# Filler products in the weight folds, an earlier second input block, another bank for the last queries and a new order of work

## The chip, the cores and the metric

The kernel runs on one core of a Trainium2 chip. The metric is the device time of one execution in microseconds (us). The core has five engines with queues of their own: TensorE (PE, matrix products and transposes; its weight loads are listed as PEld), VectorE (DVE), ScalarE (ACT), GpSimd (POOL) and SyncE (SP, which here only issues DMAs). Engines wait for one another on semaphores, and each works through its own instructions in order.

## The reference

One decoder layer with three sublayers, each followed by a layer normalisation: x = LN(x + f(x)). The input x and the context are 16 sequences of 128 positions and 128 channels, fp32.

```
# 1: attention, 16 heads of 8 channels
q_in = x Wq^T + bq;  Q = [q_in, conv3(q_in)] qproj^T        (K likewise, V = x Wv^T + bv)
tau   = sigmoid(conv1(gelu(depthwise_conv3(x))))            # per head and position
delta = sigmoid(conv1(gelu(depthwise_conv3(x))))
attn  = softmax(Q K^T / sqrt(8) * tau + delta);  x = LN(x + (attn V) Wo^T + bo)
# 2: matrix LSTM, 4 heads of 32 channels, q = x, k = v = context
ig, fg = gates([x, ctx, ctx]);  C = (q k^T / sqrt(32)) * exp(log decay + ig - row maximum), lower triangle
x = LN(x + headnorm(C / max(|sum C|, exp(-row maximum)) v) * (1 + w))
# 3: feed-forward: x and the weight rounded in blocks of 32 to a 6-bit float grid, one product plus bias
x = LN(x + FFN(x))
```

## The kernel before

The program has a hand-written stream for each engine; buffers are guarded by explicit semaphores.

**Head.** SP, ScalarE and GpSimd issue the loads (L236 to L250, L467 to L475, L288 to L293). TensorE turns the two projection weights pq and pk (L694 to L698), turns the first of four x blocks (`x_turn(0)`, four sequences each), and folds the convolution weights into them (`fold_conv`, L686). It then turns the tau and delta weights (L704 to L706), folds the query and key weights (L710), and sums the biases (L714, L715); only then come `x_turn(1)`, `x_turn(2)` and `x_turn(3)`. The turned blocks alternate between banks 0 and 2 of the eight PSUM banks, so the fourth waits until ScalarE has copied the second out (L679). ScalarE copies the first block (`x_copy`, L481), makes the middle taps of the depthwise convolutions (L491), copies the two folded weights (L537), then copies the other three blocks. VectorE copies the turned and folded weights (L1043, L1047) and adds the outer taps (L1031, L1032).

**Projections.** For each block c of four sequences `project(c, 1)` gives keys and `project(c, 0)` queries (L721 to L735, 512 columns, three taps each). Queries of blocks 0 and 2 go to bank 4, those of blocks 1 and 3 to bank 2; ScalarE copies them (L524) and GpSimd corrects the ends (`trim_ends`, L387). Between them stand the tau and delta products (`heads`, L737) and `delta_turn`.

**The ordered part.** All that follows is written in one list, `WHEN` (L39): for each named step and each of its places a slot number from 0 to 588. Each engine walks through the slots and runs the steps that are its own, so the list sets the order on each engine, while the waits set the times. Each of 16 sequences n has: `km` (GpSimd masks the keys per head, L367), `A` (four products of scores into banks 0 to 3, L846), `max` (VectorE, row maxima of the four banks, L1122), `split` (GpSimd splits the maxima in three bf16 parts, L354 to L357), `mt` and `mte` (TensorE turns them, ScalarE copies), `B` (the scores transposed, less the maxima, into the same four banks, L855 and L860), `exp` (ScalarE, L606), and `pv0` or `pv1` (the values, 64 small products into bank 4, L874). So A, max, B and exp of successive sequences share the four banks. `A` of sequence 0 waits for all four copies of queries (L838).

Per block of four sequences there are `V` and `Ve` (values, bank 6), `cT`, `cTe`, `gc`, `gcE` (the context and its gates, bank 6), `qm` (VectorE's masked queries, with the last gating in front for block 3), `xa` (GpSimd adds the output bias to x, L417) and `xm`. Per pair of sequences there is the long chain of the attention output, both later sublayers and the output: `rec, am, y1, ad1, r1, x1, x1T, gates, gab, l1, lf, F, g, gT, scan, spread, mask, dec, qk, c0, c1, hT, hTe, bk, hn, hq, vs, rh, t, z2, bn2, r2, qa, qb, xdT, xdTe, ffn, ad3, r3, yo, out`. Their small products share banks 5, 6 and 7. `spread` sends the gate sums through a scratch in DRAM to all partitions (L256, L260), and `out` issues the store, both from SP.

Of the kernel before, what the change touches and what calls it, by code (L numbers as in the profile page):

```python
# [12 lines left out]
P = 128  # L13
B = 16
# [11 lines left out]
CB = 4  # L26
NC = B // CB
CT = CB * S
G = 4
HG = H // G  # L30
PAIRS = B // 2
# [12 lines left out]
    mt=(12, 35, 51, 70, 87, 106, 133, 179, 188, 243, 252, 306, 320, 355, 383, 407),  # L44
    mte=(14, 38, 61, 72, 92, 122, 142, 182, 190, 248, 261, 309, 324, 359, 390, 424),
    B=(21, 42, 60, 82, 100, 128, 152, 194, 215, 245, 276, 310, 340, 364, 395, 423),
    exp=(25, 46, 66, 86, 108, 134, 157, 199, 223, 254, 283, 316, 345, 369, 403, 429),
    pad=(24, 33, 55, 57, 59, 111, 114, 159, 178, 214, 231, 262, 295, 329, 392, 409),
    am=(62, 103, 158, 220, 277, 344, 397, 468),
    y1=(65, 112, 160, 227, 282, 346, 402, 471),  # L50
    r1=(74, 118, 169, 238, 293, 360, 408, 479),
    x1=(78, 121, 175, 242, 301, 367, 420, 484),
    x1T=(79, 123, 186, 258, 305, 375, 433, 488),
    x1Te=(80, 124, 189, 259, 308, 386, 435, 491),
    gates=(88, 127, 198, 274, 318, 391, 439, 494),
    gab=(89, 129, 202, 278, 321, 394, 440, 495),
    l1=(90, 131, 204, 280, 328, 398, 450, 497),
    lf=(93, 137, 209, 287, 354, 399, 455, 500),
    F=(94, 138, 213, 290, 356, 406, 459, 502),
    g=(104, 139, 219, 294, 368, 410, 462, 503),  # L60
    gT=(107, 140, 221, 296, 371, 412, 483, 504),
    scan=(110, 141, 225, 298, 373, 415, 485, 506),
    spread=(113, 145, 228, 303, 376, 417, 489, 511),
# [20 lines left out]
    Ve=(17, 39, 50, 102),  # L84
    cT=(19, 41, 56, 109),
    cTe=(23, 44, 63, 116),
    gc=(26, 45, 68, 156),
    gcE=(28, 47, 71, 167),
    ct=(31, 154, 176, 281),
    qm=(1, 22, 29, 81),  # L90
    dec0=(144, 177, 263, 332, 419, 443, 516, 532),
    dec1=(148, 184, 267, 338, 425, 453, 518, 538),
    c0=(155, 200, 273, 349, 432, 456, 517, 539),
    c1=(153, 195, 270, 342, 430, 458, 522, 542),
    hT=(162, 203, 284, 362, 436, 467, 526, 545),
    hTe=(166, 218, 291, 366, 441, 472, 529, 549),
    bk=(170, 224, 307, 372, 445, 474, 530, 552),
    xa=(10, 64, 105, 205),
    xm=(20, 85, 125, 249),
    rec=(58, 99, 150, 216, 272, 341, 393, 461),  # L100
    pv0=(36, 75, 119, 174, 240, 299, 358, 413),
    pv1=(52, 95, 146, 206, 268, 335, 384, 452),
    ad1=(69, 115, 163, 234, 286, 351, 405, 476),
    x1m=(98, 165, 222, 275, 350, 431, 454, 521),
    qk=(149, 192, 265, 331, 428, 447, 515, 534),
    ad3=(256, 327, 426, 480, 531, 564, 576, 585),
    yo=(319, 387, 442, 519, 554, 570, 581, 587),
    mask=(130, 171, 251, 323, 414, 438, 507, 528),
    gel=(4,),
    h3=(5,),  # L110
    h3e=(9,),
    dt3=(16,),
    ede=(18,),
# [4 lines left out]
def decoder_kernel(nc, x, ctx, Wq_w, Wq_b, Wk_w, Wk_b, Wv_w, Wv_b, convq_w, convq_b, convk_w, convk_b,  # L118
# [3 lines left out]
    with ExitStack() as stack:  # L122
# [336 lines left out]
        def _(act):  # L459
# [53 lines left out]
            def key_query(c, n):  # L513
# [159 lines left out]
        def _(pe):  # L673
            mm = nc.tensor.matmul
# [579 lines left out]
```

## Time and profile before

| | |
|---|---|
| executions timed | 243.86 and 242.06 us, median 242.96 us |
| profiled execution | 241.09 us |
| its span, first to last instruction | 239.4 us |
| mean granted TensorE clock | 0.899 |
| busy: PE, DVE, ACT, POOL | 181.9, 160.2, 148.5, 116.9 us |
| instructions | 6385 |

The span is the time between the first and the last instruction in the profiled execution; the execution itself is 1.7 us longer. A line of the timeline gives the start, the duration of a run of like instructions of one source line, the engine, the line, the operation, what it writes and reads, the shape and the count (x8), and in brackets the engine's idle time before it and what ended that. An fp32 product is listed as two instructions (two passes), an fp32 transpose as one. A line may be split where another instruction lies between.

### The profile page before, as it was taken

The numbers are of one execution on the slowest core, as the hardware profiler recorded it, in microseconds if no ns is written. First come the engines' busy times: TensorE is split into PE (matmuls) and PEld (weight loads), VectorE is DVE, ScalarE is ACT, GpSimd is POOL, SyncE is SP. The second block draws the span as 40 slices with busy tenths as digits, with TensorE's granted clock in tenths as the row PEclk, the third lists the DMA queues.
The fourth block names the chain that finished last, engine by engine and source line by source line (L and its number), as shares of the span: only waits on it lengthen the run. The fifth ranks groups of instructions, "written<-read, shape, count | busy, mean of one in ns | idle before, by whom it ended". The sixth has DMA issues, their size and how long they took to land.

```text
span 239.4 us, 6385 instructions
## 1 busy us (share of the span) xinstructions
PE 181.9 (76%) x2215; PEld 116.3 (49%) x2215; DVE 160.2 (67%) x430; ACT 148.5 (62%) x435; POOL 116.9 (49%) x235
## 2 busy tenths in 40 slices
PE   2899999897998878798778769698877873575041
PEld 0764444345666555565555546365554652353030
DVE  1489698759554766547889795487876468485950
ACT  0759789458357555758556873846789755545331
POOL 8893122046645283285485482644282521644451
PEclk9999999999999999799999997889999798557555
DMA  6970000000000002200002002000203002200001
GB/s 167 206 186 3 1 1 1 0 3 0 3 3 0 3 3 88 79 14 4 3 5 90 0 3 91 1 4 0 99 16 110 26 3 83 96 23 3 22 22 44
DMA packets 10830, 9.02 MB, mean 38 GB/s; under 512 B 2328, under 2 KB 9728, under 8 KB 10800
## 3 DMA queue, kind: packets, MB, share of 16 engines
q1 hardware_dynamic: 9552, 8.23, 11.3%
q0 software_dynamic: 256, 0.21, 0.7%
q8 instruction: 19, 0.31, 0.5%
q10 hardware_dynamic: 992, 0.17, 0.4%
q14 instruction: 11, 0.09, 0.1%
HBM read 7.53 MB, written 1.08 MB: 36 GB/s over the span
## 4 chain that ended last, share of the span: by engine, by line
PE 51%; DVE 21%; ACT 12%; issue 11%; DMA 2%; POOL 1%; SPq 1%; ACTq 0%; DVEq 0%; POOLq 0%
PE bank L874 9%; PE bank L846 8%; DVE nm L1122 7%; PE bank L734 6%; ACT u L606 5%; PE bank L855 5%; PE bank L924 4%; PE bank L985 2%; PE bank L742 2%; PE bank L1000 2%; DVE x L1215 2%; DMA xt<-in_x_dram 2%; DVE cc L1170 2%; ACT u L491 2%; PE bank L860 1%
## 5 line engine op out<-in xcount | busy, mean ns | idle before, releaser
L1122 DVE TENSOR_REDUCE nm<-bank 128x4 f32<-128x512 f32 x64 | 39.7, 682 | 16.4 <-PE bank L846 16.4
L606 ACT ACTIVATE u<-bank 128x512 f32<-128x512 f32 x64 | 33.0, 602 | 8.9 <-PE bank L860 8.9
L846 PE MATMUL bank<-km,Q 32*128 32x512 f32 x128 | 19.6, 680 | 5.3 <-ACT u L606 4.0
L734 PE MATMUL bank<-xTp,wT 128*128 128x512 f32 x48 | 22.0, 599 | 0.0
L367 POOL TENSOR_TENSOR km<-K,own 128x512 f32<-128x512 f32 x16 | 17.1, 1070 | 9.9 <-PE bank L846 9.0
L598 ACT ACTIVATE dec<-u,g 128x128 f32<-128x128 f32 x64 | 20.0, 393 | 0.5 <-POOL u L431 0.4
L874 PE MATMUL bank<-u,vp 128*32 128x128 f32 x512 | 19.3, 297 | 0.4 <-ACT u L606 0.4
L855 PE MATMUL bank<-Qm,K 32*128 32x512 f32 x128 | 18.2, 639 | 1.3 <-DVE nm L1122 0.6
L874 PE MATMUL bank<-u,ep 128*32 128x128 f32 x512 | 17.6, 281 | 0.0
L874 PEld LDWEIGHTS bank<-u,vp 128*32 128x32 f32 x512 | 14.4, 119 | 5.7 <-issue 4.3
L354 POOL CAST nmt<-nm 128x16 bf16<-128x16 f32 x16 | 3.5, 222 | 26.5 <-issue 22.8
L437 POOL TENSOR_TENSOR hw<-hw,lnw 128x256 f32<-128x256 f32 x8 | 5.9, 739 | 20.7 <-DVE hw L1193 20.6
L874 PEld LDWEIGHTS bank<-u,ep 128*32 128x32 f32 x512 | 15.1, 115 | 0.2
L1170 DVE SCALAR_TENSOR_TENSOR cc<-bank,dec 128x512 f32<-128x512 f32 x16 | 10.6, 682 | 6.8 <-PE bank L924 6.8
L1031 DVE SCALAR_TENSOR_TENSOR u<-xTp,dw,u 128x512 f32<-128x512 f32 x16 | 12.0, 753 | 3.9 <-ACT u L491 3.9
L562 ACT ACTIVATE sq<-y 128x128 f32<-128x128 f32 x32 | 9.6, 304 | 7.9 <-DVE y L1200 6.1
L454 POOL TENSOR_SCALAR yo<-y,rs 128x128 f32<-128x128 f32 x16 | 9.5, 603 | 9.3 <-ACT rs L566 5.1
L924 PE MATMUL bank<-x1Tm,cT 64*128 64x256 f32 x64 | 12.3, 517 | 2.1 <-ACT nmT L589 1.0
L1032 DVE SCALAR_TENSOR_TENSOR u<-xTp,dw,u 128x512 f32<-128x512 f32 x16 | 12.9, 807 | 0.6
L734 PEld LDWEIGHTS bank<-xTp,wT 128*128 128x128 f32 x48 | 8.5, 189 | 9.3 <-issue 9.3
L612 ACT ACTIVATE rden<-bank 128x256 f32<-128x256 f32 x8 | 3.1, 383 | 16.0 <-PE bank L874 16.0
L425 POOL TENSOR_TENSOR x1Tm<-x1T,half 128x512 f32<-128x512 f32 x8 | 8.3, 1039 | 7.1 <-PE bank L924 6.6
(234 smaller groups left out, 440.7 us busy)
## 6 DMA issues: line engine op xcount, KB each, us to landing
u<-gate_sums SPq DMA_DIRECT2D x8, 512.0 KB, 3.5
xt<-in_x_dram SPq DMA_DIRECT2D x4, 256.0 KB, 4.8
cin<-in_ctx_dram SPq DMA_DIRECT2D x4, 256.0 KB, 5.3
out_dram<-yo SPq DMA_DIRECT2D x8, 128.0 KB, 1.8
cq<-in_L_attn_convq_w_dram SPq DMA_DIRECT2D x1, 192.0 KB, 2.5
ck<-in_L_attn_convk_w_dram SPq DMA_DIRECT2D x1, 192.0 KB, 4.6
pq<-in_L_attn_qproj_w_dram SPq DMA_DIRECT2D x1, 128.0 KB, 2.1
pk<-in_L_attn_kproj_w_dram SPq DMA_DIRECT2D x1, 128.0 KB, 2.6
```

The source lines that it names most:

```text
L367: nc.gpsimd.tensor_tensor(km[:, n % 2], K[:, n, :].unsqueeze(1).to_broadcast([P, HG, S]), own[:].unsqueeze(2).to_broadcast([P, HG, S]), AL ...
L598: ins = nc.scalar.activation(dec[:, i, v, h, :], gsum[:, p % 2, NH * v + 2 * i + h, :], ACT.Exp, bias=g[:, p % 2, v, 2 * i + h:2 * i + h + 1])
L606: nc.scalar.activation(prob[:, gg].rearrange("p i s -> p (i s)"), ps[gg][:], ACT.Exp, scale=0.5 * float(DK) ** -0.5).then_inc(exps, 1)
L734: ins = mm(ps[bank][:], wT[:, n, k, :], xTp[:, CB * c:CB * (c + 1), k:k + S], start=(k == 0), stop=(k == TAPS - 1))
L846: mm(ps[gg][:].rearrange("p (i s) -> p i s", i=HG), Q[r, n, :], km[r, n % 2], start=True, stop=True).then_inc(a_ready, 1)
L855: mm(ps[gg][:].rearrange("p (i s) -> p i s", i=HG), K[r, n, :], Qm[r, :, n, :], start=True, stop=False)
L874: ins = mm(ps[4][32 * j:32 * (j + 1), o:o + S], src[:, n % RING, w:w + 32], prob[:, j, t, :], start=(t == 0 and n % 2 == 0 and k == 0), st ...
L924: ins = mm(ps[(7, 5)[i]][:, 2 * S * v:2 * S * (v + 1)], cT[r, 2 * p + v, :], x1Tm[r, v].rearrange("p h s -> p (h s)"), start=True, stop=True)
L1031: link(nc.vector.scalar_tensor_tensor(o, xTp[:, cs, 0:S], dw[:, n, j, 0:1], o, ALU.mult, ALU.add))
L1032: nc.vector.scalar_tensor_tensor(o, xTp[:, cs, 2:S + 2], dw[:, n, j, 2:3], o, ALU.mult, ALU.add).then_inc(conv, 1)
L1122: nc.vector.tensor_reduce(nm[:, n % 2, HG * gg:HG * (gg + 1)], ps[gg][:].rearrange("p (h s) -> p h s", h=HG), AX_X, ALU.max, negate=True). ...
L1170: nc.vector.scalar_tensor_tensor(cc[:, i].rearrange("p v h s -> p (v h s)"), ps[(7, 5)[i]][:], float(DH) ** -0.5, dec[:, i].rearrange("p v ...
```

## The change

TensorE gets products that nothing reads: `keep_busy(count)` multiplies the identity with itself into bank 1, twice before pq is turned, once after pq, twice after pk, and twice after the second x block. `x_turn(1)` moves from behind the bias sums to behind the second `fold_conv`, and ScalarE's `x_copy(1)` in front of the two weight copies. The banks of the queries are exchanged: blocks 0 and 2 go to bank 2, blocks 1 and 3 to bank 4. The first product into bank 2 must then wait for all x copies, and `A` of sequence 0 waits for three copies of queries in place of four. The constant `HB` is added and not used. All lines of `WHEN` but a few get other slot numbers; shown are the ones that the prediction speaks of.

```diff
 WHEN = dict(
-    km=(0, 2, 15, 34, 40, 54, 77, 97, 136, 161, 211, 235, 285, 288, 334, 353),
-    A=(3, 7, 32, 49, 73, 91, 117, 143, 164, 181, 232, 260, 292, 325, 352, 379),
-    max=(6, 11, 37, 53, 76, 96, 120, 147, 172, 187, 236, 266, 302, 333, 357, 385),
-    split=(8, 27, 43, 67, 83, 101, 126, 151, 183, 229, 247, 271, 311, 347, 365, 396),
+    km=(0, 3, 7, 15, 44, 53, 74, 109, 139, 152, 216, 225, 283, 289, 321, 335),
+    A=(2, 11, 34, 49, 69, 91, 115, 144, 169, 181, 233, 259, 292, 328, 355, 385),
+    max=(5, 14, 36, 52, 73, 96, 118, 151, 174, 187, 238, 264, 301, 334, 363, 390),
+    split=(10, 28, 39, 59, 83, 100, 128, 156, 182, 210, 249, 294, 313, 341, 371, 396),
...
-    V=(13, 30, 48, 84),
+    V=(16, 35, 48, 106),
-    cT=(19, 41, 56, 109),
+    cT=(21, 40, 55, 132),
-    gcE=(28, 47, 71, 167),
+    gcE=(30, 47, 92, 172),
-    qm=(1, 22, 29, 81),
+    qm=(9, 22, 57, 89),
-    xa=(10, 64, 105, 205),
-    xm=(20, 85, 125, 249),
+    xa=(1, 8, 54, 77),
+    xm=(65, 70, 140, 247),
-    gab=(89, 129, 202, 278, 321, 394, 440, 495),
+    gab=(88, 127, 201, 275, 324, 394, 440, 494),
-    r3=(312, 382, 437, 499, 551, 566, 578, 586),
-    out=(389, 427, 448, 523, 558, 575, 584, 588),
+    r3=(267, 336, 452, 492, 549, 566, 578, 586),
+    out=(279, 351, 463, 505, 558, 575, 584, 588),
-    yo=(319, 387, 442, 519, 554, 570, 581, 587),
+    yo=(270, 345, 456, 495, 553, 570, 581, 587),
...
@@ scalar
-                    nc.scalar.activation(qf[:, c % 2], ps[4 - 2 * (c % 2)][:].rearrange("p (b s) -> p b s", b=CB),
+                    nc.scalar.activation(qf[:, c % 2], ps[2 + 2 * (c % 2)][:].rearrange("p (b s) -> p b s", b=CB),
...
             middle_taps(0)
+            x_copy(1)
             for n in range(2):
...
-            x_copy(1)
             x_copy(2)
@@ tensor
+            def keep_busy(count):
+
+                for _ in range(count):
+                    mm(ps[1][:, 0:P], ident[:], ident[:], start=True, stop=True)
+
+            keep_busy(2)
             for n, w in enumerate((pq, pk)):
...
                 ins.then_inc(ab_ps, 1)
+                keep_busy(1 + n)
             x_turn(0)
             fold_conv(0)
             fold_conv(1)
+            x_turn(1)
+            keep_busy(2)
             pe.wait_ge(w_t, 16 * 4)
...
             ins.then_inc(w_ps, 1)
-            x_turn(1)
             x_turn(2)
...
                     pe.wait_ge(m_sb, 2)
-                elif c == 1:
+                elif c >= 2:
+                    pe.wait_ge(read, c - 1)
+                if c == 1 or n == 0:
                     pe.wait_ge(xT_sb, NC)
-                else:
-                    pe.wait_ge(read, c - 1)
                 pe.wait_ge(xT_sb, c + 1)
-                bank = (4 - 2 * (c % 2), 3 - 2 * (c % 2))[n]
+                bank = (2 + 2 * (c % 2), 3 - 2 * (c % 2))[n]
...
                     pe.wait_ge(k_ev, NC)
-                    pe.wait_ge(q_ev, NC)
+                    pe.wait_ge(q_ev, NC - 1)
```

In each engine's order the changes that the prediction follows are these. GpSimd began with `km.1 split.0 xa.0 km.2 pad.0 split.1` and now begins with `xa.0 km.1 km.2 xa.1 split.0 km.3 pad.0 split.1`. TensorE had `gc.0 V.1 A.2 mt.1 pv0.0 cT.1 B.1` and now has `gc.0 mt.1 A.2 V.1 pv0.0 cT.1 B.1`. VectorE had `qm.0 max.0 max.1` and `max.4 qm.3 xm.1 gab.0 lf.0 max.5`, and now has `max.0 qm.0 max.1` and `max.4 gab.0 qm.3 gcE.2 lf.0 max.5`. ScalarE had `x1Te.6 r3.2 hTe.4 dec0.5` and now has `x1Te.6 hTe.4 dec0.5`, with `r3.2` behind `dec1.5`. SP had `spread.3 spread.4 out.0 spread.5 out.1` and now has `out.0 spread.3 out.1 spread.4 spread.5`.

## Rows read from the trace of the kernel before

**Rows 1.** The page's chain of waits: shares of the span by engine.

```profile
PE 51%; DVE 21%; ACT 12%; issue 11%; DMA 2%; POOL 1%; SPq 1%; ACTq 0%; DVEq 0%; POOLq 0%
```

**Rows 2.** Busy time by stage: stretch, length, PE, PEld, DVE, ACT, POOL, clock, DMA.

```profile
16.00:47.00 31.00, 30.49 (x124) 13.66 (x124) 26.36 (x48) 25.30 (x50) 7.94 (x12) 1.00 0.01 1
```

**Rows 3.** Timeline of the head: start, duration, engine, line, work [idle before, releaser].

```profile
3.08 0.66 PE L697 MATMUL bank<-ident,pq 128*128 128x128 f32 x2 [3.08 <-DMA pq<-in_L_attn_qproj_w_dram]
4.38 0.69 PE L697 MATMUL bank<-ident,pk 128*128 128x128 f32 x2 [0.64 <-DMA pk<-in_L_attn_kproj_w_dram]
6.46 1.12 PE L681 MATMUL bank<-ident,xt 128*128 128x128 f32 x4 [1.38 <-DMA xt<-in_x_dram]
...
8.64 1.49 PE L691 MATMUL bank<-abT,ck 128*128 128x128 f32 x6
...
14.78 1.07 PE L681 MATMUL bank<-ident,xt 128*128 128x128 f32 x8
16.66 5.32 PE L734 MATMUL bank<-xTp,wT 128*128 128x512 f32 x12
16.86 0.60 ACT L481 ACTIVATE xTp<-bank 128x512 f32<-128x512 f32 x1 [0.32 <-PE bank L681]
...
25.60 0.30 PEld L776 LDWEIGHTS bank<-woC,cols 128*128 128x128 f32 x2 [0.91 <-ACT wdC L551]
```

**Rows 4.** Timeline from the first key mask to the first exponentials.

```profile
40.31 1.54 POOL L367 TENSOR_TENSOR km<-K,own 128x512 f32<-128x512 f32 x1
...
47.68 0.21 POOL L387 TENSOR_TENSOR qf<-qf,bsum 128x8 f32<-128x8 f32 x1 [4.55 <-ACT qf L524]
47.81 1.14 PE L846 MATMUL bank<-km,Q 32*128 32x512 f32 x8 [1.05 <-issue]
47.84 1.03 POOL L367 TENSOR_TENSOR km<-K,own 128x512 f32<-128x512 f32 x1
49.07 2.48 DVE L1122 TENSOR_REDUCE nm<-bank 128x4 f32<-128x512 f32 x4 [2.73 <-PE bank L846]
51.69 0.20 POOL L354 CAST nmt<-nm 128x16 bf16<-128x16 f32 x1 [2.82 <-DVE nm L1122]
52.80 0.23 PE L889 MATMUL bank<-identb,nmt 128*128 128x128 bf16 x1
52.82 1.27 POOL L417 TENSOR_TENSOR xt<-xt,orow 128x512 f32<-128x512 f32 x1
57.05 2.06 ACT L606 ACTIVATE u<-bank 128x512 f32<-128x512 f32 x4
```

**Rows 5.** Timeline of TensorE from the second V to the second product B.

```profile
58.54 1.16 PE L896 MATMUL bank<-wvT,xTp 128*128 128x128 f32 x8 [0.36 <-DVE gc L1092]
59.63 1.14 PE L846 MATMUL bank<-km,Q 32*128 32x512 f32 x8
60.86 1.08 PE L874 MATMUL bank<-u,vp 128*32 128x128 f32 x32
...
63.46 1.14 PE L855 MATMUL bank<-Qm,K 32*128 32x512 f32 x8
```

**Rows 6.** Timeline of VectorE between the fifth and the sixth maxima.

```profile
78.44 0.68 DVE L1037 SCALAR_TENSOR_TENSOR Q<-th,qf 128x512 f32<-128x512 f32 x1
79.16 1.68 DVE L1099 TENSOR_SCALAR Qm<-Q,own 128x512 f32<-128x512 f32 x4
81.54 0.17 DVE L1133 TENSOR_TENSOR gb<-bank,gc 128x16 f32<-128x16 f32 x1
...
83.53 2.48 DVE L1122 TENSOR_REDUCE nm<-bank 128x4 f32<-128x512 f32 x4 [0.78 <-PE bank L846]
```

**Rows 7.** Timeline of ScalarE in the tail, around r3.2 and hTe.4.

```profile
185.41 0.30 ACT L562 ACTIVATE sq<-y 128x128 f32<-128x128 f32 x1
...
186.56 0.37 ACT L649 ACTIVATE hT<-bank 128x256 f32<-128x256 f32 x1
```

**Rows 8.** Busy time in one stretch at half the granted clock, columns as above.

```profile
98.94:102.35 3.41, 3.41 (x64) 2.96 (x64) 2.48 (x4) 1.40 (x5) 0.32 (x2) 0.50 0.43 153
```

More of the change, by code:

```diff
@@ L30 @@
 HG = H // G
+HB = G // 2
 PAIRS = B // 2
@@ L46 @@
[L46 to L53, printed above, removed]
@@ L54 @@
-    x1Te=(80, 124, 189, 259, 308, 386, 435, 491),
-    gates=(88, 127, 198, 274, 318, 391, 439, 494),
-    gab=(89, 129, 202, 278, 321, 394, 440, 495),
[L57 to L63, printed above, removed]
@@ L98 @@
-    xa=(10, 64, 105, 205),
-    xm=(20, 85, 125, 249),
[L100 to L106, printed above, removed]
-    yo=(319, 387, 442, 519, 554, 570, 581, 587),
-    mask=(130, 171, 251, 323, 414, 438, 507, 528),
+    km=(0, 3, 7, 15, 44, 53, 74, 109, 139, 152, 216, 225, 283, 289, 321, 335),
@@ new lines @@
+    A=(2, 11, 34, 49, 69, 91, 115, 144, 169, 181, 233, 259, 292, 328, 355, 385),
+    max=(5, 14, 36, 52, 73, 96, 118, 151, 174, 187, 238, 264, 301, 334, 363, 390),
+    split=(10, 28, 39, 59, 83, 100, 128, 156, 182, 210, 249, 294, 313, 341, 371, 396),
+    mt=(13, 31, 56, 79, 97, 113, 137, 177, 188, 241, 254, 310, 323, 352, 391, 410),
+    mte=(17, 33, 60, 80, 101, 120, 142, 184, 190, 243, 258, 314, 331, 357, 397, 412),
+    B=(23, 41, 58, 82, 99, 126, 157, 195, 215, 246, 273, 312, 342, 370, 395, 422),
@@ new lines @@
+    exp=(26, 46, 64, 86, 107, 134, 163, 200, 223, 251, 282, 319, 346, 374, 404, 429),
+    pad=(25, 29, 32, 43, 67, 104, 112, 143, 160, 186, 219, 286, 304, 330, 361, 372),
+    am=(63, 102, 161, 221, 276, 347, 398, 465),
+    y1=(66, 111, 167, 228, 281, 349, 403, 469),
+    r1=(71, 116, 175, 239, 291, 359, 420, 478),
+    x1=(75, 119, 176, 240, 298, 365, 423, 481),
+    x1T=(78, 121, 189, 257, 306, 381, 433, 488),
+    x1Te=(81, 122, 191, 260, 309, 388, 435, 491),
+    gates=(85, 125, 199, 272, 322, 392, 437, 493),
@@ new lines @@
+    gab=(88, 127, 201, 275, 324, 394, 440, 494),
+    l1=(90, 129, 209, 278, 338, 400, 446, 497),
+    lf=(93, 130, 212, 287, 358, 405, 449, 500),
+    F=(94, 136, 214, 290, 367, 409, 458, 502),
+    g=(103, 138, 220, 293, 373, 411, 461, 506),
+    gT=(105, 141, 222, 295, 377, 414, 483, 507),
+    scan=(108, 146, 226, 299, 379, 416, 485, 509),
+    spread=(110, 147, 229, 302, 382, 418, 489, 514),
+    nGT=(131, 179, 242, 318, 441, 462, 496, 513),
+    d=(135, 185, 250, 320, 443, 468, 498, 515),
@@ new lines @@
+    em=(148, 218, 303, 354, 447, 472, 503, 541),
+    hn=(180, 231, 311, 380, 450, 476, 533, 552),
+    hq=(183, 235, 315, 384, 455, 484, 536, 554),
+    vs=(194, 244, 317, 387, 457, 487, 539, 555),
+    rh=(197, 248, 327, 399, 466, 499, 544, 559),
+    t=(198, 252, 340, 401, 470, 512, 546, 560),
+    z2=(202, 255, 350, 408, 473, 516, 548, 563),
+    bn2=(207, 261, 360, 417, 482, 522, 557, 568),
+    r2=(211, 274, 364, 419, 486, 524, 561, 571),
+    qa=(213, 280, 369, 425, 490, 525, 562, 573),
@@ new lines @@
+    qb=(227, 288, 375, 444, 501, 535, 565, 577),
+    x2b=(230, 316, 406, 428, 504, 556, 567, 579),
+    xdT=(232, 305, 383, 459, 508, 540, 569, 580),
+    xdTe=(234, 308, 386, 464, 511, 543, 572, 582),
+    ffn=(253, 326, 421, 477, 527, 551, 574, 583),
+    r3=(267, 336, 452, 492, 549, 566, 578, 586),
+    out=(279, 351, 463, 505, 558, 575, 584, 588),
+    V=(16, 35, 48, 106),
+    Ve=(19, 38, 50, 124),
+    cT=(21, 40, 55, 132),
+    cTe=(24, 42, 76, 145),
+    gc=(27, 45, 87, 165),
+    gcE=(30, 47, 92, 172),
@@ new lines @@
+    ct=(62, 133, 300, 376),
+    qm=(9, 22, 57, 89),
+    dec0=(149, 171, 262, 332, 413, 439, 517, 532),
+    dec1=(154, 192, 265, 339, 426, 448, 520, 537),
+    c0=(155, 203, 271, 348, 432, 454, 519, 538),
+    c1=(159, 196, 268, 344, 430, 453, 523, 542),
+    hT=(162, 204, 284, 366, 436, 467, 526, 545),
+    hTe=(168, 208, 296, 368, 438, 471, 529, 547),
+    bk=(178, 224, 307, 378, 442, 474, 530, 550),
+    xa=(1, 8, 54, 77),
+    xm=(65, 70, 140, 247),
+    rec=(61, 98, 158, 217, 269, 343, 393, 460),
@@ L109 @@
+    pv0=(37, 72, 117, 173, 237, 297, 362, 415),
+    pv1=(51, 95, 153, 206, 266, 337, 389, 451),
+    ad1=(68, 114, 170, 236, 285, 353, 407, 475),
+    x1m=(84, 164, 205, 277, 356, 431, 479, 521),
+    qk=(150, 193, 263, 333, 427, 445, 518, 534),
+    ad3=(256, 329, 424, 480, 531, 564, 576, 585),
+    yo=(270, 345, 456, 495, 553, 570, 581, 587),
+    mask=(123, 166, 245, 325, 402, 434, 510, 528),
     gel=(4,),
[L110 to L113, printed above, removed]
+    h3=(6,),
+    h3e=(12,),
@@ L114 @@
+    dt3=(18,),
+    ede=(20,),
 )
```

30 lines of the change are left out of this document (removed).

## The prediction

> **What bounds the kernel now.** I read the chain of waits first, then busy time by stage, then the order of work in three places that the diff touches. The chain is TensorE for half of the span, and no DMA to speak of [rows 1]. In the stage from 16 to 47 us TensorE is busy 30.49 of 31.00 us [rows 2]: projections and heads in a row, so whatever moves their first product moves the whole stage. After it come 16 blocks that share the four score banks: product A, maxima on VectorE, product B, exponentials on ScalarE, then the next A. A takes 1.14, the maxima 2.48, B 1.14 and a tail, the exponentials 2.06 us [rows 4, 5], one after another, and what stands between these in an engine's order delays it only when it is longer than the step that it stands beside.
>
> The readers should see in the head that TensorE waits for data three times before 6.46 us, that the same 128-column transposes take 1.12 us for four at 6.46 and 1.07 us for eight at 14.78, and that six passes at 8.64 still take 1.49 us [rows 3]. The granted clock reads 1.00 in the stage of rows 2; up to 10 us the durations say the lower of the two levels (1.2 GHz), by 14.8 us the upper (2.4 GHz). What the engine did before it rose was the folds, without a gap.
>
> **Fillers.** A filler is an fp32 product of 128 columns, two passes. At the lower level a pass is 1.49 / 6 = 0.25 us with its drain, about 0.21 us in a stream [rows 3]. The first two (four passes, 0.85 us) start when the identity is there, at about 3.05 us, and put the transposes of pq from 3.08 to 3.9; the next (0.43) ends at about 5.0, which pushes the transposes of pk from 4.38 to 5.0; the last two (0.85) end at about 6.5. The first x block is what the engine waits for at 6.46 [rows 3], so these five cost between 0 and 0.2 us; I take 0. The Trainium skill (TensorE: Matmul & The Clock Gate, Part 1) says that the default is the lower rate, that sustained products lift it, and that the point where this happens varies from run to run; Part 4 says that transposes do not count as busy in the same way. The trace agrees as far as it goes: the transposes up to 7.5 us ran slowly and the rise came after real products.
>
> If the fillers lift the clock before 6.46, the four transposes save up to 0.45 us and the path behind them (ScalarE's copy, VectorE's taps, the copies of the folded weights, the query weights' fold L710) comes that much earlier; if not, nothing. The last two fillers and the second x block stand between the folds, which end at 10.13 (8.64 + 1.49), and the turn of the tau and delta weights. At the upper level they are 8 passes of 0.107 us (half of the lower level's 0.213; 1.07 / 8 at 14.78 is a little more for its drain) [rows 3], 0.86 us, of which the waits for small weights and for VectorE's copies take some. L710 moves between -0.2 (all of the clock's gain, less what fills) and +0.4 us (half of 0.86 uncovered); I take +0.2.
>
> **Second x block and its copy.** Removed from between the weight sums and the third block: four transposes (0.43 us) and, more, the round trip to ScalarE: the last block's transposes begin only at 16.19 (16.66 less 0.47) after its copy. Now blocks three and four are turned back to back, 0.86 us after about 14.98. The projection starts at about 15.85 instead of 16.66 [rows 3]: 0.8 us, bounds 0.6 and 1.2 by where L710 falls. ScalarE copies the last block by 16.8 instead of 17.46, 0.65 us earlier, bounds 0.5 and 1.0; its gelus and weight copies release TensorE at 25.60 after an idle 0.91 [rows 3], so the smaller figure passes. I take **0.75 us** for the stage's end.
>
> **Last queries in bank 4.** The first product A waits at 47.81 for the copy of the last queries, idle 1.05 [rows 4]. With that wait gone it starts at about 46.0: 0.75 from above and about 1.05 from the wait. The new extra wait (projection of queries, block 0, for all four x copies) is hidden: that projection is the second half of the 5.32 us at 16.66 [rows 3] and so begins near 18.5, and the last copy ends by 16.8; without that cover it would hold TensorE for what is missing.
>
> **Where that goes.** GpSimd, not TensorE, takes it. Before, GpSimd trims the last queries at 47.68, masks one block's keys (1.03), and is then idle 2.82 us until the maxima are there, and splits them at 51.69; xa comes after [rows 4]. The new order puts xa.0, km.1, km.2 and xa.1 ahead of split.0: 1.27 + 1.03 + 1.03 + 1.27 us and four hand-overs of 0.08, 4.9 us. The trim, which still needs the query copy, ends at 47.89 - 0.75 = 47.14; split.0 then starts at about 52.05, 0.35 us **later** than before although the maxima end near 49.8. Behind split.0 on TensorE wait, in order, the transpose of the maxima (52.80), V.0, dt3, cT.0 and B.0, and behind V.0 on ScalarE its copy, the table load and the first exponentials at 57.05 [rows 4]. All of these come about 0.35 us later. Bounds: -0.1 (head gain 1.2) and +0.85 (a masking step stretched to 1.54, as at 40.31 beside VectorE's work, in place of 1.03) [rows 4].
>
> On that stretch: VectorE now runs qm.0 (1.68 us for such a four) in the same time as km.2 and xa.1, where before they were apart. The Trainium skill (SBUF — State Buffer, Who interferes with whom) says that the two engines share a port pair as an exclusive lock, so the later one blocks for a whole instruction. By that rule split.0 would come later by the rest of an instruction each time; the masking step at 40.31 agrees in sign.
>
> **The blocks behind it.** A.2 before waited for V.1 (58.54, 1.16 us) until 59.63, although the exponentials had ended at 59.11 (57.05 + 2.06). Now V.1 follows A.2: it saves 0.37 there. But the shadow of the maxima (2.48 us and two hand-overs) was full already: values 60.86, cT.1, then B.1 at 63.46 with no slack [rows 5]. V.1 in the same shadow adds its streaming time, 8 x 0.107 = 0.86 us, less the transpose of maxima that left (0.16): B.1 about 0.65 late. Sum up to B.1: +0.35 - 0.37 + 0.65 = +0.65.
>
> Next, VectorE: before, the last gating and its four masked queries (0.68 + 1.68) ran at 78.44 while the gate products were on their way, and gab.0 followed at 81.54 [rows 6]. Now gab.0 stands ahead of them and waits for those products; the 2.36 us and the sums of gcE.2 (about 0.35) come after it, and max.5 after those. gab.0 comes at about 81.2 (81.54 + 0.65, less about 0.95 for xm.1, which filled the time before it and left), max.5 at 81.2 + 0.37 + 2.36 + 0.35 + 0.2 = 84.5 instead of 83.53: +1.0, of which 0.65 came in; own cost 0.35. From there to block 15 the moves I could follow exchange places within shadows (V.3 and cT.3, hT.0 before gc.3, xdT.0 before A.10, r3.0 and r3.1 in ScalarE's idle time before rec): 0, bounds -1.5 and +1.0, the size of one stretch at the lower clock below.
>
> **Tail.** Its order is nearly unchanged. r3.2 (five operations from 185.41) no longer stands before hTe.4, which starts at 186.56 right behind it [rows 7]; part of these 1.15 us is wait for its product anyway: -0.4, bounds -0.8 and 0.
>
> **Queues passed.** SP's out.0 and out.1 now stand ahead of spread.3 and spread.4, so a late yo.0 or yo.1 would hold back a spread of gate sums, the mask and the decays of that pair; r3.0 and r3.1 move ahead too, so I take 0. On GpSimd yo.0 stands ahead of km.12, pad.11 and split.11 and waits there for r3.0; the keys are wanted only one block later, so 0 again, and up to 1 us (inside the bound above) if r3.0 is late.
>
> **Sum.** +0.65 + 0.35 + 0 - 0.4 = +0.6 us. The profiled execution took 241.09 us (span 239.4), so 241.7; the middle of the three executions shown is 242.06, which gives 242.7, and the median of the runs shown (242.96) is higher still. I forecast **242.2**, between the two, with 240.7 to 243.7 as this case's own range, chance 0.50: no change that can be told. A measurement of this kernel tells about 2%, 4.9 us: 238.1 and 247.8 are the limits.
>
> **Rivals.** *The head gain goes through* (0.22): if GpSimd's four steps fit before the maxima, the head's 0.75 passes in place of the +0.35: 242.2 - 1.1 = 241.1, and 240.6 at the head's upper bound of 1.2. For it: TensorE bounds the stage before. Against it: the 4.9 us above.
>
> *The order saves in every block* (0.13): if each of 16 blocks loses a wait like A.2's 0.37, that is 5.9 us less: 236.3. For it: the free share of issue in the chain, 11% [rows 1]. Against: three places followed closely give one saving and two losses.
>
> *GpSimd slows the loop* (0.15): split, masks and x sums now meet VectorE's SBUF work. Decides when xa.0 to xa.1 take over 5.5 us: each further 0.1 is lost in the first exponentials. With 1.3 us there, and one more stretch of values at the lower clock, where 64 passes took 3.41 us [rows 8] against 1.9 at 60.86 [rows 5], 1.5 us: 245.0; about half of this case lies above 245, a third above 247.8.
>
> That the fillers do not lift the clock is inside the forecast, for it changes 0.2 to 0.4 us.
>
> **Range and chances.** 238.0 to 245.8 leaves out most of the third case's lower half and the last case's upper part, together 0.2. Faster by over 2%: 0.13 and 0.02 for a second case that meets a saving of the third, 0.15. Slower: 0.06. Within: 0.79.
>
> **What would show it.** After: L681 for the first block shorter than 1.12 us if the fillers work; the first L734 near 15.85; the first L846 near 46.0; the first split (L354) at 52.0 and not at 49.9; the first exponentials at 57.4; B.1 near 64.1; max.5 near 84.6. I am wrong if split.0 starts with the maxima, or if the gain or loss up to max.5 is not passed on to the end.

## The result and the profile after

The changed kernel is **slower: 1.0175 of the time of the kernel before, 95% interval 1.0124 to 1.0226** (medians 248.6 us over 27 runs and 244.45 us over 26). Timed once more beside later experiments it was at 1.0266 (1.0191 to 1.034). The prediction said 242.2 us and no difference. The profiled execution took 248.86 us (span 247.1) against 241.09 (239.4); it lies in the upper half of the changed kernel's times, so only places are read from it, and the ratios given here compare the faster executions of each kernel alone.

In this profile the head did what the forecast said. TensorE's timeline of the kernel after (start, duration, engine, line, work, idle before and releaser), to be held against [rows 3, 4]:

```profile
6.57 0.66 PE L682 MATMUL bank<-ident,xt 128*128 128x128 f32 x4 [0.39 <-DMA xt<-in_x_dram]
...
15.76 1.45 PE L743 MATMUL bank<-xTp,wT 128*128 128x512 f32 x3
...
45.84 1.14 PE L855 MATMUL bank<-km,Q 32*128 32x512 f32 x8
```

The first block's transposes take 0.66 us where they took 1.12, the projection starts at 15.76 instead of 16.66, and the first product A at 45.84 instead of 47.81, with no wait in front. What follows is new. The same timeline, all engines, a few lines of 46 to 68 us:

```profile
46.99 1.27 POOL L418 TENSOR_TENSOR xt<-xt,orow 128x512 f32<-128x512 f32 x1
47.13 2.48 DVE L1131 TENSOR_REDUCE nm<-bank 128x4 f32<-128x512 f32 x4 [3.22 <-PE bank L855]
...
48.33 2.16 POOL L368 TENSOR_TENSOR km<-K,own 128x512 f32<-128x512 f32 x2
49.53 3.44 DVE L1108 TENSOR_SCALAR Qm<-Q,own 128x512 f32<-128x512 f32 x4
...
50.33 1.14 PE L855 MATMUL bank<-km,Q 32*128 32x512 f32 x8
...
50.57 1.33 POOL L418 TENSOR_TENSOR xt<-xt,orow 128x512 f32<-128x512 f32 x1
51.96 0.27 POOL L355 CAST nmt<-nm 128x16 bf16<-128x16 f32 x1
...
53.38 0.23 PE L898 MATMUL bank<-identb,nmt 128*128 128x128 bf16 x1 [1.91 <-POOL nmt L358]
...
56.38 2.09 PE L864 MATMUL bank<-Qm,K 32*128 32x512 f32 x8
...
58.83 1.88 PE L916 MATMUL bank<-wgc,cT 128*128 128x12 f32 x8
59.02 2.06 ACT L607 ACTIVATE u<-bank 128x512 f32<-128x512 f32 x4 [1.34 <-PE bank L869]
...
61.23 2.09 PE L855 MATMUL bank<-km,Q 32*128 32x512 f32 x8 [0.40 <-ACT u L607]
63.25 1.81 PE L905 MATMUL bank<-wvT,xTp 128*128 128x128 f32 x8
...
67.45 1.14 PE L864 MATMUL bank<-Qm,K 32*128 32x512 f32 x8
```

GpSimd works through xa.0, km.1, km.2 and xa.1 and splits the first maxima at 51.96, where the forecast had it. But A.1 is over at 51.47, and TensorE stands **idle for 1.91 us** until the transposes of the maxima. From 54.4 its work takes twice as long: product B 2.09 instead of 1.14 [rows 5], A.2 2.09, V.1 1.81. The granted clock by stage (stretch, length, busy time of PE, PEld, DVE, ACT, POOL, then the clock) says the same:

```profile
47.00:60.00 13.00, 9.68 (x72) 5.36 (x72) 9.82 (x16) 7.08 (x15) 9.07 (x19) 0.78 0.00 1
54.40:64.60 10.20, 9.23 (x54) 5.51 (x53) 3.99 (x10) 5.26 (x10) 2.80 (x11) 0.50 0.00 0
```

B.1 comes at 67.45 instead of 63.46 [rows 5], 4.0 us late, and this shift stands unchanged up to the sixth maxima (87.53 against 83.53 in [rows 6]). In the second profile of the changed kernel the wait is the same (1.90 us) and the lower clock falls on 59.5 to 66.3 us; B.1 is at 67.53.

In block 6, where the kernel before had its own stretch at the lower clock [rows 8], 1.6 us come back. The rest is lost in blocks 11, 12 and 15. The shift grows from 2.7 us (B.10) to 5.75 (B.12), and to 7.0 at the last exponentials, which end at 191.81 instead of 184.80. Gates of pair 4 and A.13, kernel after:

```profile
153.35 0.17 PE L974 MATMUL bank<-ident,nG 8*128 8x8 f32 x1
153.35 0.84 DVE L1192 TENSOR_TENSOR n<-n 128x8 f32<-128x8 f32 x1
154.22 0.42 DVE L1195 TENSOR_REDUCE n<-hq 128x8 f32<-128x256 f32 x1
...
154.67 0.75 DVE L1196 TENSOR_TENSOR n<-n 128x8 f32<-128x8 f32 x1
155.35 0.15 DVE L1171 TENSOR_TENSOR dd<-bank,fs 128x8 f32<-128x8 f32 x1
...
155.86 0.58 PE L958 MATMUL bank<-wgx,x1T 128*128 128x8 f32 x4 [2.33 <-DVE dd L1171]
...
158.29 2.09 PE L855 MATMUL bank<-km,Q 32*128 32x512 f32 x8
```

The new order has vs.2 (L1195, L1196) ahead of d.3 (L1171) on VectorE. The products for d.3 are there at 153.5, but d.3 runs at 155.35, behind vs.2. The gates wait 2.33 us for it, behind them stands A.13, which in its turn runs at half the clock, 2.09 us. In the kernel before, the same gates waited 0.74 us:

```profile
150.71 0.58 PE L949 MATMUL bank<-wgx,x1T 128*128 128x8 f32 x4 [0.74 <-DVE dd L1162]
```

### The profile page after: what moved, and what is told of

It reads as the page before. It is cut to its first block, busy times and chain, and to the rows that moved or that the text cites. A ratio compares the mean times of both kernels' runs of the same rounds, so it can differ in the third digit from the quotient of the medians.

```text
span 247.1 us, 6415 instructions
## 1 busy us (share of the span) xinstructions
PE 188.5 (76%) x2229; PEld 121.6 (49%) x2229; DVE 162.6 (66%) x430; ACT 148.8 (60%) x435; POOL 115.7 (47%) x235
## 4 chain that ended last, share of the span: by engine, by line
PE 46%; DVE 19%; issue 13%; ACT 13%; POOL 3%; DMA 2%; ACTq 2%; DVEq 0%; POOLq 0%
PE bank L883 8%; PE bank L855 7%; PE bank L864 5%; DVE nm L1131 5%; ACT u L607 4%; PE bank L933 4%; DMA d2b<-in_L_attn_del_b_dram 2%; ACT u L492 2%; PE bank L994 2%; PE bank L743 2%; PE bank L1009 2%; DVE cc L1179 2%; DVE x L1224 2%; PE bank L958 2%; PE bank L984 2%
## 5 line engine op out<-in xcount | busy, mean ns | idle before, releaser
L855 PE MATMUL bank<-km,Q 32*128 32x512 f32 x128 | 20.8, 720 | 4.8 <-ACT u L607 4.8
L864 PE MATMUL bank<-Qm,K 32*128 32x512 f32 x128 | 19.2, 670 | 1.4 <-DVE nm L1131 1.2
L432 POOL TENSOR_SCALAR_AFFINE_SELECT u<-u 128x1024 f32<-128x1024 f32 x8 | 8.8, 1096 | 9.9 <-DMA u<-gate_sums 9.3
L492 ACT ACTIVATE u<-xTp,db,dw 128x512 f32<-128x512 f32 x16 | 11.7, 804 | 0.1
```

Source lines behind the costliest of these rows:

```text
L492: nc.scalar.activation(u[:, c % 2, n, j, :].rearrange("p (b s) -> p b s", b=CB), xTp[:, CB * c:CB * (c + 1), 1:S + 1], ACT.Identity, bias= ...
L855: mm(ps[gg][:].rearrange("p (i s) -> p i s", i=HG), Q[r, n, :], km[r, n % 2], start=True, stop=True).then_inc(a_ready, 1)
L864: mm(ps[gg][:].rearrange("p (i s) -> p i s", i=HG), K[r, n, :], Qm[r, :, n, :], start=True, stop=False)
```

## Experiments

**Theory:** GpSimd's x sums (`xa`) ahead of the first split leave TensorE idle, its clock falls, and that is the loss. **Rival 1:** the rest of the new order, at full clock. **Rival 2:** bank 4, through the early first A. **Rival 3:** the fillers and the early x block. **Rival 4:** VectorE and GpSimd in each other's way, and V.1 in the shadow of the maxima. **Rival 5** came with the second group: the head's fillers are worth more than forecast. Ratios are to the kernel before, run in turn with each group; the groups are 1 to 4, 5 to 7 with 16, 8 to 11, 12 to 15, and 17 with 18.

**1. The order of before** in the changed kernel (fillers, x block and bank 4 stay).

```diff
-WHEN = dict( ... )   # the new order
+WHEN = dict( ... )   # the order of the kernel before
```

> Changed kernel (fillers, early second x block, bank 4) with the order table of the kernel before. Theory (GpSimd's x sums ahead of the first split leave TensorE idle for 1.9 us, and the granted clock then falls for 10 us): the split follows the first maxima at about 49.9, TensorE's longest idle time between 46 and 54 is under 1.0 us, no lower-clock stretch there, the first exponentials at about 56, and a time of 0.990 to 1.000 of the kernel before. Rival 1 (it is the rest of the new order, at full clock): the same time, 0.990 to 1.000, so this run does not part it from the theory. Rival 2 (the early first product A makes the gap by itself): a lower-clock stretch near 54 stays and the ratio is 1.010 to 1.020. Rival 3 (the fillers and the early x block cost it): ratio 1.010 to 1.020 with no stretch near 54.

Measured: **0.9907** (0.9861 to 0.9954). The clock stays at 1.00 from 47 to 65 us, and the first exponentials are at 55.95. Everything but the order is a gain of about 1%; rivals 2 and 3 are out.

**2. The new order alone** in the kernel before.

```diff
-WHEN = dict( ... )   # the order of the kernel before
+WHEN = dict( ... )   # the new order
```

> Kernel before with the new order table alone: no fillers, the x block late, the last queries in bank 2, so the first product A at 47.8. Theory: the trim comes at 47.7, GpSimd's four steps end at 52.6, the transposes of maxima at about 53.7, behind an A.1 that ends near 53.0, so TensorE's idle time there is under 1.2 us, the lower-clock stretch near 54 is missing or short, and the ratio to the kernel before is 1.000 to 1.010. Rival 1 (the rest of the new order): 1.012 to 1.025, without a stretch near 54. Rivals 2 and 3 (bank 4, head): 0.995 to 1.005.

Measured: 1.0387 (1.0277 to 1.0497), outside every forecast. TensorE's head in this run:

```profile
8.58 1.49 PE L691 MATMUL bank<-abT,ck 128*128 128x128 f32 x6
11.21 0.45 PE L704 MATMUL bank<-ident,td 32*128 32x32 f32 x2 [1.14 <-DMA d2b<-in_L_attn_del_b_dram]
...
18.40 2.96 PE L681 MATMUL bank<-ident,xt 128*128 128x128 f32 x12
```

The row of the kernel before that answers to the second of these:

```profile
10.51 0.42 PE L704 MATMUL bank<-ident,td 32*128 32x32 f32 x2 [0.38 <-DMA d2b<-in_L_attn_del_b_dram]
```

TensorE waits 1.14 us for the del bias in place of 0.38. Behind that the products stay slow: twelve transposes take 2.96 us where eight took 1.07 [rows 3], and the first A is at 52.38 instead of 47.81. So part of this ratio belongs to the head (see 8).

**3. The x sums late**, the one thing moved back.

```diff
-    xa=(1, 8, 54, 77),
+    xa=(10, 43, 54, 77),
```

> Changed kernel with one thing moved back: the first two of GpSimd's x sums (xa.0, xa.1) stand behind the first split and behind pad.3 again. Theory: the first split at about 49.6, the transposes of maxima right behind A.1 at about 51.5 with under 0.5 us idle, no lower-clock stretch between 50 and 64, product B.0 1.14 us long, B.1 at 62.0 to 63.5, ratio to the kernel before 0.990 to 1.003. Rival 1 (the rest of the new order): B.1 as early, but the ratio stays at 1.010 to 1.020. Rivals 2 and 3: the stretch or the ratio stays, 1.010 to 1.020.

Measured: 1.0037 (0.9984 to 1.009). The wait behind A.1 is gone (transposes at 52.09). A stretch of 3.4 us at the lower clock came at 58.9 all the same, so B.1 was at 64.85, later than forecast; and the ratio stays 1.3% above experiment 1. The x sums are a large part, not all.

**4. TensorE kept busy** behind A.1, order unchanged.

```diff
                 if (n := turn(slot, "mt")) is not None:
+                    if n == 0:
+                        pe.wait_ge(q_ev, NC)
+                        for _ in range(8):
+                            mm(ps[4][:, 0:P], ident[:], ident[:], start=True, stop=True)
                     pe.wait_ge(msplit, n + 1)
```

> Changed kernel, order and all, with eight 128-column fp32 products into bank 4 that nothing reads between A.1 and the first transposes of maxima, so that TensorE works where it stood idle for 1.91 us. Theory (the clock, not the late split itself, is most of the loss): granted clock 1.00 from 47 to 60, B.0 1.14 us, gate products 1.06 us, first exponentials at 57.4 to 57.9, B.1 at 64.3 to 65.3 instead of 67.45, ratio to the kernel before 1.003 to 1.011. Rival 4 (VectorE and GpSimd in each other's way, and V.1 in the shadow of the maxima, at any clock): B.1 at 66.5 or later although the clock stays up, ratio 1.014 to 1.022.

Measured: 1.0112 (1.0023 to 1.0201). TensorE in that run:

```profile
51.99 2.05 PE L898 MATMUL bank<-ident 128*128 128x128 f32 x16
53.98 0.23 PE L902 MATMUL bank<-identb,nmt 128*128 128x128 bf16 x1
...
56.49 1.14 PE L864 MATMUL bank<-Qm,K 32*128 32x512 f32 x8
...
60.33 1.14 PE L855 MATMUL bank<-km,Q 32*128 32x512 f32 x8 [0.40 <-ACT u L607]
61.40 1.16 PE L909 MATMUL bank<-wvT,xTp 128*128 128x128 f32 x8
...
64.96 1.14 PE L864 MATMUL bank<-Qm,K 32*128 32x512 f32 x8
```

The split is as late as in the changed kernel, but the products keep their 1.14 us and B.1 is at 64.96, 2.5 us earlier (3.1 us earlier if both are counted from their first A, here at 46.44). The clock is the larger part of the early loss; rival 4 falls, though V.1 costs its share: A.2 to B.1 takes 4.63 us here and 3.83 in [rows 5], 0.8 more.

**5, 6. The order cut in two** behind the exponentials of block 6: new then old, and old then new (what the first part has done already is left out of the second).

```diff
-WHEN = dict( ... )   # the new order
+WHEN = dict( ... )   # new (old) up to exp 6, then the rest in the old (new) order
```

> Head and banks of the changed kernel; the new order up to the exponentials of block 6, from there what is left in the order of the kernel before. Theory (the x sums ahead of the first split, and the lower clock behind them, are all that the order costs): as the changed kernel, 1.012 to 1.020 of the kernel before, B.1 near 67.4. Rival 1 (the rest of the new order costs about as much, in blocks 9 to 15): half of the loss is gone, 1.000 to 1.008.

> Head and banks of the changed kernel; the order of the kernel before up to the exponentials of block 6, from there the new order. Theory: as with the order of before throughout, 0.987 to 0.995, first exponentials at about 56. Rival 1 (the rest of the new order): 1.000 to 1.008, with more time at the lower clock between 140 and 165 us and the last exponentials of block 15 ending 5 to 7 us later than with the order of before.

Measured: new early 0.9909 (0.9854 to 0.9964), new late 1.0164 (1.0068 to 1.026). Both lie outside what either side forecast, and neither is clean. The first has the early loss in its trace (B.1 at 67.18, 6.1 us behind experiment 1 at A.7) and 2.9 us of it at the last exponentials. The second loses 5.9 us against experiment 1 between B.6 and B.8, at the seam, where the changed kernel loses 0.3: it tells little of the new order as it stands. Repeated (14), the first came to 0.9984.

**7. Without the fillers**, with the old order.

```diff
-            keep_busy(2)
...
-                keep_busy(1 + n)
...
-            keep_busy(2)
```

> Changed kernel with the order table of before and without the fillers of the head (7 products of 128 columns left out that nothing reads); the early second x block and bank 4 stay. Prediction's step (the fillers change 0.2 to 0.4 us): ratio 0.990 to 0.996, first product A at 46.0 to 46.5. Rival 5 (the fillers keep the clock up where a small weight comes late: TensorE then waits over 1 us behind the folds and the durations of its products stay at the lower level to about 20 us): where the del bias is late, the first product A is at 49 to 51 and the time 3 to 5 us longer; the median of all runs 2 to 4 us above that with the fillers.

Measured: 0.9886 (0.9833 to 0.9939), level with 0.9907; the first A at 46.34 against 46.09 in experiment 1. But in the sixteen profiles that have the changed head with its fillers (the changed kernel, and all experiments but 2, 7 and 8) the first A lies anywhere from 45.46 to 46.97, so these 0.25 us are not shown to be the fillers'. With the old order they are worth nothing that can be told. A stretch of 3.4 us at the lower clock came at 57.7 in this profile, without any wait behind A.1.

**8. The new order with the fillers**, head and banks otherwise as before.

```diff
+            keep_busy(2)
             for n, w in enumerate((pq, pk)):
...
+                keep_busy(1 + n)
...
             fold_conv(1)
+            keep_busy(2)
```

> Kernel before with the new order and the seven filler products of the head, but the second x block and the banks as before. In the run without fillers the head's products stayed slow to about 20 us behind a late del bias and the first product A came at 52.4; the ratio was 1.0387. If the fillers keep that away: first product A at 47.3 to 48.0, ratio 1.015 to 1.025, 4 to 5 us less. If the late bias and the slow head are not the fillers' matter: 1.030 to 1.045 as without.

Measured: 1.0159 (1.0064 to 1.0255), first A at 47.94: 2.3% less than experiment 2, and no slow head. That the fillers kept it away is not shown: the bias was waited for only 0.52 us here, not 1.14, and the two runs are of different groups. In experiment 7, without fillers, the slow head did not come either; there the second x block's transposes stand ahead of the product that needs the bias, and it did not wait.

**9 to 11. The changed kernel again, d.3 put back, and both places put back.**

```diff
-    d=(135, 185, 250, 320, 443, 468, 498, 515),
+    d=(135, 185, 250, 315, 443, 468, 498, 515),
-    xa=(1, 8, 54, 77),       # 11 only
+    xa=(10, 43, 54, 77),
```

> The changed kernel as it is, beside the three others of this call on the same chip, as their yardstick: 1.012 to 1.022 of the kernel before under every theory.

> Changed kernel with one small operation of VectorE put back: d.3 (the sums dd of pair 3, 0.15 us) ahead of vs.2 instead of behind it. Theory of the late order (TensorE's gates of pair 4 wait 2.33 us for d.3, which VectorE reaches only after vs.2 and the ScalarE step that vs.2 waits for; A.13 and the blocks behind stand in that line, and a lower-clock stretch of 6.8 us follows the wait): gates idle 0.6 to 0.9 us, A.13 earlier by 1.4 to 3.5 us against B.10, ratio to the kernel before 0.5 to 1.4 per cent lower than the changed kernel's, so near 1.005 to 1.012. Rival (the clock's stretches fall where they fall, and each wait saved comes back as another): the gates' wait is gone and the ratio within 0.4 per cent of the changed kernel's.

> Changed kernel with d.3 ahead of vs.2 and the first two x sums of GpSimd behind the first split and pad.3. If these two places are what the new order costs: 0.990 to 0.999 of the kernel before, as with the order of before (0.9907). If the rest of the new late order costs too: 1.000 to 1.006. If the early place costs nothing that lasts (the run with the new order up to block 6 alone came to 0.9909): as with d.3 alone.

Measured: 1.0266 (1.0191 to 1.034), 1.0161 (1.0047 to 1.0275), **0.9952 (0.99 to 1.0005)**. With d.3 ahead, the dd row and the gates read:

```profile
154.88 0.17 PE L974 MATMUL bank<-ident,nG 8*128 8x8 f32 x1
155.55 0.17 DVE L1171 TENSOR_TENSOR dd<-bank,fs 128x8 f32<-128x8 f32 x1
...
156.08 0.58 PE L958 MATMUL bank<-wgx,x1T 128*128 128x8 f32 x4 [1.02 <-DVE dd L1171]
```

The wait falls from 2.33 us (1.88 in 9) to 1.02 and the ratio by 1.0%, but those two intervals overlap, and 9 and 10 are both above their forecasts (at most 1.022 and 1.012). The profiles support it. From B.11, the last product B ahead of d.3, to the end of the last exponentials the six with the new order and d.3 in its late place (the changed kernel, 2, 3, 4, 8, 9) take 38.45 to 39.72 us, the four with d.3 put back (10, 11, 15, 18) 35.95 to 37.49, and the kernel before 36.19; but profiles with the old late order reach 38.83 as well. With the x sums late as well, the order is level with the old one; 10 against 11, of one group and with intervals apart, gives the price of the x sums' place as 2.1%.

**12 to 15. The x sums early in the old order; both places mended by filling.** 12 is experiment 1 again, as the yardstick; 13 is experiment 1 with the x sums and km.2 ahead of the first split; 14 is experiment 5 again; 15 is experiment 4 with `d` as in 10.

```diff
-    km=(0, 2, 15, 34, ...   # 13
+    km=(0, 2, 5, 34, ...
-    xa=(10, 64, 105, 205),
+    xa=(1, 7, 105, 205),
```

> The changed kernel with the order of before once more, as the yardstick of this call: 0.986 to 0.996 of the kernel before.

> As the yardstick, with GpSimd's xa.0, km.2 and xa.1 ahead of the first split and nothing else of the new order. Theory (these steps leave TensorE idle behind A.1 and the granted clock falls): idle of 1.5 to 2 us before the first transposes of maxima, a lower-clock stretch between 54 and 64, B.1 3 to 5 us later than the yardstick. If that loss lasts: ratio 1.000 to 1.012. If the old late order gives it back, as the run with the new order up to block 6 did: 0.988 to 0.996, with lower-clock stretches of the yardstick (96.7, 124.0) missing.

> The new order up to block 6 and the old one behind it, once more beside the yardstick. If the first result (0.9909) holds: within 0.4 per cent of the yardstick, although B.1 is 4 to 5 us late. If it was luck of those executions: 1.000 to 1.012.

> Changed kernel with its order, the x sums early, but with eight products that nothing reads in TensorE's wait behind A.1 and with d.3 ahead of vs.2. If the clock is what the early x sums cost: no lower-clock stretch between 47 and 64, B.1 near 65, ratio 0.996 to 1.004, close to the run with both places put back (0.9952). If it is the late split and the crowding of VectorE and GpSimd: as with d.3 alone, 1.010 to 1.018.

Measured, in this order: yardstick 0.9839 (0.972 to 0.9958), x sums early 0.9971 (0.991 to 1.0033), new early 0.9984 (0.9895 to 1.0073), filled **0.9933 (0.9865 to 1.0)**. In the old order the early x sums cost 1.8 us at B.1 (64.22 against 62.43), which is waits: TensorE was idle for 1.55 us and the clock did not fall there in that profile. With the wait filled and d.3 put back, the new order keeps its early x sums and is level with experiment 11. Filling takes 1.0161 (10) to 0.9933, intervals apart: in the new order the early x sums cost through the clock. The cost of d.3's place is told by 4 against 15: 1.0112 to 0.9933. In both pairs the two runs are of different groups.

**16 to 18. Fillers in the tail**, on experiment 1 (twice) and on experiment 15: 75 products into score bank 0, after the exponentials have left it, sized from TensorE's idle times there.

```diff
+            tail_fill = {("xdT", 3): 2, ("ffn", 3): 5, ("gT", 6): 5, ...,
+                         ("qk", 6): 8, ("qk", 7): 4, ..., ("bk", 7): 25, ..., ("ffn", 6): 6, ("xdT", 7): 2}
...
+                for name, i in tail_fill:
+                    if slot == WHEN[name][i]:
+                        for _ in range(tail_fill[name, i]):
+                            mm(ps[0][:, 0:P], ident[:], ident[:], start=True, stop=True)
```

> Changed kernel with the order table of before, and 75 products of 128 columns that nothing reads, into score bank 0, in TensorE's waits behind the last values (from 190 us on), each group sized from the idle time in that place. Theory that the clock's stretches are what idle TensorE costs: granted clock above 0.9 behind 190 us, TensorE's products there half as long, the tail 2 to 5 us shorter, ratio to the kernel before 0.972 to 0.985. Rival (the tail is round trips of the other engines; fillers stand in the way of the products): 0.989 to 1.000.

> The order of before with the changed head and banks and the fillers in the tail, once more: 0.965 to 0.980 of the kernel before if the first result (0.9723) holds.

> The changed kernel's order with d.3 put back, the eight fillers behind A.1 and the 75 fillers of the tail. If the two places are all that the new order costs and the tail's gain is the clock's: 0.968 to 0.985, level with the run beside it. If the new order costs more that the fillers only hid: 0.990 to 1.000.

Measured: **0.9723 (0.9644 to 0.9802)**, again 0.9824 (0.9662 to 0.9985), on the new order 0.9855 (0.9789 to 0.992). The second missed its forecast (0.965 to 0.980), and its wide interval does not part it from the order of before without these fillers. From 199 to 235 us, experiment 1 first, then 16 (columns as above):

```profile
199.00:235.00 36.00, 15.82 (x87) 10.97 (x87) 22.11 (x74) 16.57 (x68) 15.82 (x23) 0.55 0.14 44
```

```profile
199.00:235.00 36.00, 25.96 (x217) 22.13 (x217) 22.78 (x78) 17.44 (x71) 16.55 (x23) 0.95 0.16 49
```

The clock goes from 0.55 to 0.95, and from the last exponentials to the end it takes 51.3 us instead of 54.8. Experiment 16 is faster than both kernels, and than experiments 1 and 7 (7 is of its group), intervals apart.

The profile of 18 also limits what was said of filling. It has the eight products behind A.1 as 4 and 15 have, and still a stretch at half the clock came, so B.1 was at 65.78:

```profile
60.20:63.60 3.40, 3.40 (x28) 2.25 (x24) 2.34 (x4) 0.40 (x1) 0.15 (x1) 0.50 0.00 0
```

## Why the prediction was wrong

**Right, by its own steps.** The projection at 15.76 (15.85 forecast); the first A at 45.84 (46.0); the split at 51.96 (52.05) behind four steps of 4.9 us, so that GpSimd takes up the head's gain; A.2's saving (the shift falls from 1.97 at the first exponentials to 1.60); V.1 in the shadow (0.65 forecast, 0.8 in experiment 4).

**Luck, or right by a wrong reading.** The fillers' lift of the clock before the first x block came in this profile (0.66 us), but not when the same kernel was run again (1.12 us in 9): of the sixteen profiles with this head five show 0.66 us, one 0.92 and ten 1.11 or 1.12. The forecast passed on only 0.75 us of the head because it took TensorE to be idle for 0.91 us before 25.60. That row is one of the weight loads (PEld) [rows 3]; TensorE's own product there began at 25.60 right behind the one before it, at 24.75 in the changed kernel, and the projection's whole 0.9 us passed.

**The step that failed first** is the one that turned the late split into +0.35 us for all behind it. It followed the order of work on GpSimd and not what TensorE does meanwhile: A.0 and A.1 came earlier, by the same forecast, and the split did not, so the difference had to appear as TensorE's idle time. The products behind it ran at half the clock, and B.1 was 4.0 us late instead of 0.65. In experiment 15, where the idle time is filled and the split comes as late behind the first A as in the changed kernel, the forecast's own numbers nearly come out: first exponentials at 57.17 (57.4 forecast), B.1 at 64.00 (64.1), with a first A that is half a microsecond early at 45.46 (46.0). So the sum was that of a kernel at full clock; the missing term is the clock's, some 3.1 us from the first A to B.1 (21.6 us in the changed kernel, 18.5 in 4 and 15). The third rival had the right engine and one lower-clock stretch more, but its condition (the four steps over 5.5 us) was not met and its price of 1.5 us was that of one stretch of values.

**The second** is the term of 0 for blocks 6 to 15. The swap of vs.2 and d.3 was not among the moves followed. It holds the gates, and with them A.13, for 2.33 us where the kernel before waited 0.74. Its bound of +1.0 was the size of one lower-clock stretch; the shift grew by 3 us from B.10 to B.12, 2.2 of them behind that wait. Nor was the loss up to the sixth maxima passed on to the end as it was, which the forecast had named as a sign of being wrong: it went from 4.0 to 2.4 us in block 6 and to 7.0 at the last exponentials.

**gab.0's own +0.35** was 0: the shift is 4.0 us at B.1 and at the sixth maxima, and 0.54 at both in experiment 15. (The working gives 84.5 us for these maxima; the 84.6 among the signs is a slip.) **The tail's -0.4** was +0.7 in the two profiles (55.3 against 54.6 us from the last exponentials to the end), but about -0.5 in 10, 11 and 15 (54.0, 54.2, 54.0); no experiment parts r3.2 from the rest, so that stays open.

**The head's gain** is lost only with the new order. With the old one, where GpSimd's x sums do not stand in the way, it goes through: 0.9907 or about 2.3 us, in the trace 1.15 us from A.2 on and the rest where lower-clock stretches fall.

**How much each place costs stays open in part.** With d.3 mended the early x sums cost 2.1% (10 against 11), in the old order 1.3% (13 against 12, overlapping intervals), in experiment 5 nothing that could be told, and on repeating it 1.5% (14 against 12, overlapping too). The traces suggest why these differ, though no run shows it alone: an early loss moves all later waits against the clock's stretches, and these then fall on other products. From 47 to 185 us the mean clock (the third figure from the end) reads, in the changed kernel and then in 1, 11 and 15:

```profile
47.00:185.00 138.00, 112.22 (x1725) 73.88 (x1729) 94.26 (x245) 84.19 (x250) 70.96 (x145) 0.92 0.07 23
```

```profile
47.00:185.00 138.00, 114.58 (x1831) 75.12 (x1827) 95.03 (x255) 91.30 (x278) 75.62 (x149) 0.96 0.09 27
```

```profile
47.00:185.00 138.00, 114.04 (x1827) 75.68 (x1827) 94.47 (x255) 90.07 (x271) 74.31 (x147) 0.96 0.08 27
```

```profile
47.00:185.00 138.00, 114.65 (x1823) 75.93 (x1823) 96.43 (x255) 88.58 (x267) 72.91 (x147) 0.96 0.08 27
```

The three orders that are level have the same mean clock, 0.96, in these profiles, as has the kernel before; the changed kernel has 0.92. It is not a measure of the order alone, for experiment 12, which is 1 again, has 0.94.

## What to carry to other kernels

When a step that feeds TensorE comes earlier and the next one on another engine does not, write down TensorE's idle time between them, and charge not the idle time alone but the products behind it at half the clock. Before a queue is put in a new order, look for small operations that free a bank or feed a product (here 0.15 us of VectorE) and must not stand behind one that waits for another engine. Where such a gap can't be closed, products that nothing reads can hold the clock up, in the tail too, if a bank is free; behind A.1 they did so in two profiles of three.

## What the runs showed of the hardware

A wait of 1.90 to 1.92 us behind A.1 was followed by half the clock, for 6.8 to 10.2 us of the next 15, in all five profiles that had it (the changed kernel twice, experiments 5, 10 and 14). Waits of 1.45, 1.45 and 1.55 us (2, 8 and 13) were followed by 3.4 us of it, none and none. Without a wait there 3.4 us came in 3, 7 and 18 and none in the other profiles. So the long wait goes with more time at the lower clock, but is not its only cause, and how long a wait it takes is not shown. The Trainium skill (TensorE: Matmul & The Clock Gate, Part 1) says that the lower rate is the default and that activity releases it. Most of the experiments agree, for eight products in the wait kept the clock at 1.00 from 47 to 65 us in 4 and 15, and 75 in the tail lifted it from 0.55 to 0.95; in 18 the eight did not keep it up.

VectorE's four masked queries (L1108) took 3.44 us beside GpSimd's km.2, xa.1 and first split, and 1.66 us at 55.29, where GpSimd stood still, while the maxima beside xa.0 and km.1 kept their 2.48. The Trainium skill (SBUF — State Buffer, Who interferes with whom) says that the two engines share one pair of ports as an exclusive lock and that a tensor_reduce never contends for it; the durations agree with both. The price was VectorE's, not GpSimd's: xa.1 took 1.33 instead of 1.27.

In the head of experiment 2, 0.76 us more of waiting for a small weight (1.14 against 0.38) went with a first product A that was 4.6 us late, since TensorE's products stayed slow up to the projection.
